# Two attention layers of a float32 Perceiver stack on one core: denominators turned and summed on VectorE, late keys, and 32-column stationary operands in the latent attention

## The chip, the cores and the metric

The kernel runs on 1 core of one Trainium2 chip. The metric is the device time of one execution in microseconds (us), lower is better. All arithmetic is float32; where a product needs the speed of the round mode (fp32r), an operand is split into a high and a low part and three matmuls are added.

## The reference, cut to what matters

Six blocks follow each other on 128 tokens of width 512, each with a layer norm ahead and a residual behind: cross attention (32 heads, 4 key heads, 2048 context tokens and the 128 latents, 17 tiles of 128 keys), latent attention, a mixture of three experts, a second cross attention (32 heads, 8 key heads, 16 tiles), a state space block, and a gated linear layer.

```python
# cross attention, both layers
q = norm(x) @ Wq ; k = ctx @ Wk ; v = ctx @ Wv
p = softmax(q @ k.T / sqrt(128))
x = x + (p @ v) @ Wo
# latent attention: 32 heads, one latent of width 32 shared by all heads
a = rms(norm(x) @ [Wq_a, Wkv_a]) ; c = a[:, kv latent]
p = softmax(causal(q_h @ k_h.T)) ; out = sum over h of ((p_h @ c) @ Wv_h) @ Wo_h
```

## The kernel before, in words

Nothing is scheduled by a compiler: every engine runs instructions in the order in which the program writes them, and waits on counted semaphores. TensorE writes to eight PSUM banks.

**Cross attention.** The 32 heads are done in eight groups (g) of four, so that a matmul has 512 columns. `attention_plan` writes one list of steps, and each engine walks it and picks its own. In the loop of group g, the probabilities of g are used while the scores of group h = g + 1 are made. Step i of it holds, for tile i of the keys: `EXP` (ScalarE), `SUB` of the next tile's maximum (VectorE, line 961), `PV` (TensorE, line 756, the product with the values), `SUM` (GpSimd, line 995: `total` += probabilities), and for tile i - DELAY of the next group `S` (TensorE, lines 483 to 485, three matmuls), `KEEP` (ScalarE) and `MAX` (VectorE, line 945). DELAY is 2. Where the next group has new keys (three of the loops of layer 0, all seven with a next group in layer 1), a chunk `K` of the projection is put into steps 0, 4, 8, 12 (and 16), and its eviction `KOUT` (ScalarE line 821 or 825 to `k_hi`, VectorE line 860 or 920 to `k_lo`) at the end of that step; new values (`V`, `VOUT`) likewise.

Between two loops stands `boundary(g, h)`: the query projection `QA`, `QB`, `QC` of the group after (line 685), `HOLD` (the unnormalised output of g to SBUF), `TURN` and `NEG` (the maxima of h across partitions: four transposes, line 737, and a reduction, line 953), `QCOL` (the queries out of PSUM, line 897 or 899), `COLS` (the denominators of g: `total` as stationary operand, one column of ones moving, line 545), `INV` (reciprocal), `ROW` (the maxima spread over the partitions, line 744), and the first two of four output projections `WO` (line 775), whose results `XADD` (line 975) scales by `INV` and adds to x. `QA`, `K`, `V`, `TURN` and `WO` take the three work banks 5, 6, 7 in turn, and wait until the bank's last reader is done.

The last group has no next group. GpSimd sums its tiles 0 to 10 (`POOL_TILES` is 11); for the others TensorE makes column sums (`COL`, line 545) behind each `PV`.

**Latent attention.** For each head, `products` multiplies `m_wvpad` (the value weights, 32 columns that stand at 32j of 128, the rest zero; j is the head's place in its quad of four) by `m_wo`; four heads of a quad add up in one bank, and `product` (ScalarE, line 1172) evicts it. Heads are spread over the PE program one to three at a time. `latents` (line 1114) does the same with `m_cpad`, four copies of the latent with zeros around. GpSimd clears and fills both (`mla_pool_weights`, `mla_pool`). The loop over eight quads n makes queries (1086, 1076, 1077), scores (1094), turned probabilities (1103), latents (1114) and projections (1121).

Of the kernel before, what the change touches and what calls it, by code (L numbers as in the profile page):

```python
# [83 lines left out]
DELAY = 2  # L84
POOL_TILES = 11


def attention_plan(layer, tiles, per_kv, per_pair):
# [15 lines left out]
    def boundary(g, h, leftover):  # L104
# [41 lines left out]
    for g in range(GROUPS):  # L146
# [5 lines left out]
        for i in range(tiles + DELAY):  # L152
            k = i - DELAY
# [31 lines left out]
            plan += evictions  # L185
# [16 lines left out]
    "COL": {},  # L202
# [23 lines left out]
    "COLS": {"e_cols": 1},  # L226
    "INV": {"e_inv": 1},
# [23 lines left out]
    "pool_steps": [("m_cleared", 2), ("m_spread", 6), ("m_cpad_clear", 1), ("m_cpad_ready", 4)],  # L251
# [11 lines left out]
def build(nc, a, out):  # L263
# [15 lines left out]
    with ExitStack() as ctx:  # L279
# [70 lines left out]
        m_cpad = place("m_cpad", [TOK, 4, P])  # L350
        m_u = place("m_u", [P, 8, TOK])
        m_wvpad = place("m_wvpad", [P, NHEAD, P], at=k_base)
# [188 lines left out]

        def column_sums(pe, g, rows_of, start, stop):

            for h in range(4):
                mm = pe.matmul(banks[:, OUT_BANKS[(g + 1) % 2], h:h + 1], rows_of[:, h * P:(h + 1) * P], ones[:, 0:1],  # L545
                               start=start and h == 0, stop=stop and h == 3)
            return mm

        class Cross:
# [104 lines left out]
            def pe(self, pe):  # L654
# [15 lines left out]
                def visit(e, t):  # L670
# [76 lines left out]
                    elif kind == "PV":  # L747
# [5 lines left out]
                        if tile == 0 and g:  # L753
                            pe.wait_ge(self.sem("e_inv"), t.at("e_inv"))
# [4 lines left out]
                    elif kind == "COL":  # L759
                        g, tile = e[1:]  # L760
                        if tile == POOL_TILES:
                            pe.wait_ge(self.sem("held"), t.at("held"))
                        column_sums(pe, g, scores[:, self.unit(e) % SLOTS, :], tile == POOL_TILES, False)
                    elif kind == "COLS":
                        g = e[1]
                        pe.wait_ge(self.sem("sums"), t.at("sums"))
                        if g:
                            pe.wait_ge(self.sem("held"), t.at("held", 1))
                        column_sums(pe, g, total, g < GROUPS - 1, True).then_inc(self.sem("e_cols"), 1)
# [88 lines left out]
            def dve(self, dve, early=None):  # L858
# [3 lines left out]
                def visit(e, t):  # L862
# [92 lines left out]
                    elif kind == "SUB":  # L955
# [5 lines left out]
                        nc.vector.tensor_tensor(s, s, banks[:, MAX_BANK, :], ALU.add).then_inc(self.sem("subs"), 1)  # L961
                    elif kind == "INV":
                        g = e[1]
                        dve.wait_ge(self.sem("e_cols"), t.at("e_cols"))
                        nc.vector.reciprocal(stat[:, 4:8], banks[:, OUT_BANKS[(g + 1) % 2], 0:4]
                                             ).then_inc(self.sem("e_inv"), 1)
# [16 lines left out]
            def pool(self, pool):  # L983
                def visit(e, t):
                    if e[0] == "SUM":
# [3 lines left out]
                        if e[2] == 0:  # L989
                            if e[1]:  # L990
                                pool.wait_ge(self.sem("e_cols"), t.at("e_cols"))
# [56 lines left out]
        def mla_pe(pe):  # L1048
            done = [0]

            def products(count):

                for h in range(done[0], done[0] + count):
                    q = h // 4
                    if h % 4 == 0 and q >= 2:
                        pe.wait_ge(*reach("m_w2_ready", q - 1))
# [3 lines left out]
                done[0] += count  # L1060
# [45 lines left out]
            def latents(n):  # L1106

                pe.wait_ge(*reach("m_pT_ready", n + 1))
                if n == 0:
                    pe.wait_ge(*reach("m_cpad_ready", 4))  # L1110
                else:
# [4 lines left out]
                mm.then_inc(sem("m_u_full"), 1)  # L1116
# [8 lines left out]
            pe.wait_ge(*reach("m_spread", 6))  # L1125
            absorbed(0)
            products(1)
# [10 lines left out]
            absorbed(1)  # L1138
            products(3)
# [3 lines left out]
            products(1)  # L1143
            q_up(0)
            products(2)
            for n in range(QUADS + 2):
# [6 lines left out]
                if n < QUADS - 2:  # L1153
                    products(2)
# [6 lines left out]
                if n < QUADS - 2:  # L1161
                    products(2)

        def mla_act(act):
# [18 lines left out]
            ln_act(act, 1)  # L1183
            act.wait_ge(*reach("m_latent", 1))
# [960 lines left out]
```

## Time and profile before

| | us |
|---|---|
| median of 3 runs | 1249.29 (1248.72 to 1253.49) |
| the profiled execution's own time | 1249.61 |
| its span | 1247.8 |
| TensorE busy in the span | 1187.6 (95%) |
| VectorE, ScalarE, GpSimd busy | 728.7, 603.4, 446.5 |
| granted TensorE clock, mean | 0.986 |
| layer 0, from the first boundary to the last group's | 70 to 378 |
| latent attention | 404 to 482 |
| layer 1, the same part | 563 to 951 |

TensorE is busy nearly all the time, so the table alone says little of what a change is worth. It has to be read stage by stage: where TensorE stands still, for whom, and which of its instructions could be fewer.

### The profile page before, as it was taken

What the parts mean: (1) busy time and instruction counts of PE and PEld (TensorE: products, weight loads), DVE (VectorE), ACT (ScalarE), POOL (GpSimd) and SP (SyncE); (2) the same over time, 40 slices, a digit from 0 to 9 for tenths busy, and PEclk for the clock granted to TensorE, in tenths of its full rate; (3) what the DMA queues carried; (4) which work ended last, traced back from release to release, by engine and by line L of the source; (5) the groups of instructions that cost most, each with busy time, mean ns of one, the idle gap of its engine ahead of it and who ended that gap; (6) DMA issues with size and microseconds to landing.
All of it is one profiled execution on the core that took longest, in us unless ns stands there. A gap on an engine that the chain in (4) does not pass through costs nothing.

```text
span 1247.8 us, 17243 instructions
## 1 busy us (share of the span) xinstructions
PE 1187.6 (95%) x6016; PEld 878.0 (70%) x6016; DVE 728.7 (58%) x1352; ACT 603.4 (48%) x1219; POOL 446.5 (36%) x367
## 2 busy tenths in 40 slices
PE   7999999999999997999999999999999888999996
PEld 6966767866755666697777678777865677878772
DVE  5376574366585442346554755565466468777782
ACT  4364463454563343235433533353345268878761
POOL 0054463344466000004332523243246026565650
PEclk9999999999999999999999999999999899999997
DMA  8012112022015627201101120211017269888800
GB/s 281 1 35 76 33 61 68 1 68 68 9 35 176 186 84 255 68 9 51 60 18 59 40 71 1 77 52 42 10 34 278 78 223 328 292 304 293 291 34 9
DMA packets 73424, 129.73 MB, mean 104 GB/s; under 512 B 6632, under 2 KB 17131, under 8 KB 73084
## 3 DMA queue, kind: packets, MB, share of 16 engines
q1 hardware_dynamic: 73340, 128.63, 31.2%
q8 instruction: 50, 0.82, 0.3%
q14 instruction: 34, 0.28, 0.1%
HBM read 128.29 MB, written 0.33 MB: 103 GB/s over the span
## 4 chain that ended last, share of the span: by engine, by line
PE 89%; DVE 5%; ACT 3%; issue 2%; DMA 0%; POOL 0%; SPq 0%; POOLq 0%; DVEq 0%; ACTq 0%
PE banks L756 18%; PE banks L483 13%; PE banks L484 12%; PE banks L485 12%; PE banks L685 4%; PE banks L775 4%; PE banks L1537 4%; PE banks L1597 4%; PE banks L1058 2%; PE banks L1577 2%; PE banks L545 2%; PE banks L1562 1%; PE banks L1563 1%; PE banks L1567 1%; DVE s_conv L1830 1%
## 5 line engine op out<-in xcount | busy, mean ns | idle before, releaser
L995 POOL TENSOR_TENSOR total<-total,scores 128x512 f32<-128x512 f32 x237 | 306.7, 1294 | 266.8 <-ACT scores L847 253.9
L945 DVE TENSOR_TENSOR top<-top,banks 128x512 f32<-128x512 f32 x248 | 170.1, 686 | 232.2 <-ACT scores L842 230.9
L842 ACT ACTIVATE scores<-banks 128x512 f32<-128x512 f32 x264 | 157.1, 595 | 272.3 <-PE banks L485 269.4
L756 PE MATMUL banks<-scores,values 128*128 128x512 f32 x528 | 267.9, 594 | 2.6 <-ACT scores L847 2.6
L847 ACT ACTIVATE scores<-scores 128x512 f32<-128x512 f32 x264 | 165.2, 629 | 60.1 <-DVE scores L961 57.1
L961 DVE TENSOR_TENSOR scores<-scores,banks 128x512 f32<-128x512 f32 x264 | 176.8, 679 | 4.6 <-PE banks L744 4.6
L483 PE MATMUL banks<-q_hi,k_hi 128*128 128x512 f32 x264 | 161.8, 613 | 8.5 <-issue 6.6
L483 PE MATMUL banks<-wv_hi,ctx_hi 128*128 128x256 f32 x392 | 124.0, 316 | 0.0
L756 PEld LDWEIGHTS banks<-scores,values 128*128 128x128 f32 x528 | 98.0, 188 | 36.8 <-ACT scores L847 11.0
L1774 POOL TENSOR_TENSOR gate_lo<-s_w,gate_hi 128x512 fp32r<-128x512 f32 x64 | 93.3, 1489 | 68.0 <-ACT gate_hi L1717 68.0
L485 PE MATMUL banks<-wv_hi,ctx_lo 128*128 128x256 f32 x392 | 110.9, 283 | 0.0
L484 PE MATMUL banks<-wv_lo,ctx_hi 128*128 128x256 f32 x392 | 110.8, 283 | 0.0
L483 PE MATMUL banks<-ctx_hi,wk_hi 128*128 128x512 f32 (+1 forms) x208 | 97.5, 469 | 8.1 <-DVE ctx_lo L526 8.1
L484 PE MATMUL banks<-q_lo,k_hi 128*128 128x512 f32 x264 | 104.2, 395 | 0.0
L485 PE MATMUL banks<-q_hi,k_lo 128*128 128x512 f32 x264 | 103.4, 392 | 0.0
L992 POOL COPY total<-scores 128x512 f32<-128x512 f32 x16 | 9.8, 611 | 248.7 <-ACT scores L847 248.7
L483 PEld LDWEIGHTS banks<-q_hi,k_hi 128*128 128x128 f32 x264 | 49.9, 189 | 64.1 <-issue 53.1
L1537 PE MATMUL banks<-xlnT,s_w 128*128 128x128 f32 x640 | 78.3, 283 | 4.9 <-DVE s_conv L1830 4.9
L483 PEld LDWEIGHTS banks<-wv_hi,ctx_hi 128*128 128x128 f32 x392 | 75.0, 191 | 8.4 <-issue 6.7
L484 PEld LDWEIGHTS banks<-wv_lo,ctx_hi 128*128 128x128 f32 x392 | 75.0, 191 | 8.3 <-issue 7.7
L484 PE MATMUL banks<-ctx_lo,wk_hi 128*128 128x512 f32 (+1 forms) x208 | 80.6, 388 | 0.0
L485 PE MATMUL banks<-ctx_hi,wk_lo 128*128 128x512 f32 (+1 forms) x208 | 80.6, 387 | 0.0
(266 smaller groups left out, 1957.9 us busy)
## 6 DMA issues: line engine op xcount, KB each, us to landing
s_w<-s_in SPq DMA_DIRECT2D x36, 1024.0 KB, 5.8
ring<-Wq SPq DMA_DIRECT2D x64, 256.0 KB, 4.2
ring<-Wo SPq DMA_DIRECT2D x64, 256.0 KB, 2.8
s_w<-s_out SPq DMA_DIRECT2D x16, 1024.0 KB, 5.5
m_wo<-m_wo SPq DMA_DIRECT2D x32, 256.0 KB, 3.0
s_acum<-acum_rows SPq DMA_DIRECT2D x16, 512.0 KB, 6.1
e_w<-e_w SPq DMA_DIRECT2D x6, 1024.0 KB, 9.5
ring<-Wk SPq DMA_DIRECT2D x12, 256.0 KB, 3.5
```

What stands on the lines that cost most here:

```text
L483: pe.matmul(dst, w_hi, m_hi, start=start and n == 0, stop=False)
L484: pe.matmul(dst, w_hi, m_lo, start=False, stop=False)
L485: mm = pe.matmul(dst, w_lo, m_hi, start=False, stop=stop and n == len(pairs) - 1)
L685: mm = pe.matmul(dst[:, h * P:(h + 1) * P], w[c][:, h * P:(h + 1) * P], xlnT[:, c, :], start=(c == 0), stop=(c == 3))
L756: pe.matmul(banks[:, OUT_BANKS[g % 2], :], values[:, tile, kv * P:(kv + 1) * P], scores[:, u % SLOTS, :], start=(tile == 0), stop=(tile == ...
L842: nc.scalar.activation(scores[:, u % SLOTS, :], banks[:, u % SCORE_BANKS, :], ACT.Copy).then_inc(self.sem("s_kept"), 1)
L847: nc.scalar.activation(s, s, ACT.Exp).then_inc(self.sem("exps"), 1)
L945: ins = nc.vector.tensor_tensor(top[:], top[:], s, ALU.max)
L961: nc.vector.tensor_tensor(s, s, banks[:, MAX_BANK, :], ALU.add).then_inc(self.sem("subs"), 1)
L995: ins = nc.gpsimd.tensor_tensor(total[:], total[:], s, ALU.add)
L1537: mm = pe.matmul(banks[:, 3 + m % 2, t * P:(t + 1) * P], w[:, c, t * P:(t + 1) * P], xlnT[:, c, :], start=(c == 0), stop=(c == 3))
L1774: ins = nc.gpsimd.tensor_tensor(gate_lo[:, c, :], s_w[:, n % NSLOT, c, :], gate_hi[:, c, :].bitcast(F32), ALU.subtract)
```

## The change

1. **Denominators.** `COLS` becomes `SUMT` and moves ahead of `TURN`: `total` is transposed (four transposes), and `INV` on VectorE is now a reduction of that bank and a reciprocal. `SUMT` takes a work bank.
2. **The last group.** `POOL_TILES` becomes 12. The `COL` steps are gone; VectorE adds the later tiles into bank 0 (`ACC`), then GpSimd's total (`TOTAL`) and the last tile (`ALL`).
3. **Late tiles.** In loops with new keys the scores stand three steps behind, not two, and what step 0 would have evicted (`KOUT` 0) is put behind the exponential and the subtraction of step 1.
4. **Latent attention.** The stationary operands are the bare 32 columns (`m_wvc`, a slice of `m_a`), and each matmul writes 32 partitions of the bank. The padded tiles and GpSimd's work on them are gone. `products` goes by whole quads: four quads stand ahead of the loop, the other four at the end of its steps 0 to 3.

```diff
-DELAY = 2
-POOL_TILES = 11
+POOL_TILES = 12
@@ boundary
         o += ([("HOLD", g)] if old else []) + leftover
+        o += [("SUMT", g), ("INV", g)] if old else []
         o += [("TURN", h), ("NEG", h)]
         o += [("QB", h + 1), ("QC", h + 1), ("QCOL", h + 1)] if more else []
-        o += [("COLS", g), ("INV", g)] if old else []
         o += [("ROW", h)]
@@ loop of a group
-        for i in range(tiles + DELAY):
-            k = i - DELAY
+        delay = 3 if new_keys else 2
+        for i in range(tiles + delay):
+            k = i - delay
...
+            if i == 1:
+                plan += held_back
+            if not ahead and POOL_TILES + 1 < i < tiles:
+                plan += [("ACC", g, i - 1)]
+            if not ahead and i == tiles:
+                plan += [("TOTAL", g)]
...
-                plan += [] if ahead or i <= POOL_TILES else [("COL", g, i - 1)]
...
-            plan += [("HOLD", g), ("COLS", g), ("INV", g)]
-            plan += [e for j in range(4) for e in (("WO", g, j), ("XADD", g, j))]
+            plan += [("HOLD", g), ("ALL", g), ("WO", g, 0), ("SUMT", g), ("INV", g), ("XADD", g, 0)]
+            plan += [e for j in range(1, 4) for e in (("WO", g, j), ("XADD", g, j))]
@@ TensorE, SUMT
+                        dst = bank_for(self.work_bank(t), "e_sum", t.at("e_sum") + 1)
...
+                        for h in range(4):
+                            mm = pe.transpose(dst[:, h * P:(h + 1) * P],
+                                              (total if g < GROUPS - 1 else top)[:, h * P:(h + 1) * P], ident)
@@ latent attention, products and latents
-                    pe.matmul(banks[:, PRODUCT_BANK[q % 2], :], m_wvpad[:, h, :], m_wo[:, h % WO_SLOTS, :],
-                              start=(h % 4 == 0), stop=(h % 4 == 3)).then_inc(sem("m_wo_used"), 1)
+                    pe.matmul(banks[32 * j:32 * j + 32, PRODUCT_BANK[q % 2], :], m_wvc[:, h, :], m_wo[:, h % WO_SLOTS, :],
+                              start=True, stop=True).then_inc(sem("m_wo_used"), 1)
...
-                    mm = pe.matmul(banks[:, 0, 0:P], m_cpad[:, j, :], m_pT[:, n % 2, j * P:(j + 1) * P],
-                                   start=(j == 0), stop=(j == 3))
+                    pe.matmul(banks[32 * j:32 * j + 32, 0, 0:P], m_a[:, 192:224], m_pT[:, n % 2, j * P:(j + 1) * P],
+                              start=True, stop=True).then_inc(sem("m_u_full"), 1)
@@ latent attention, the loop
-                if n < QUADS - 2:
-                    products(2)
...
-                if n < QUADS - 2:
-                    products(2)
+                if n < QUADS - 4:
+                    products(n + 4)
```

Because `SUMT` takes a turn of the three work banks, the first `WO` of a boundary now gets the bank that `QA` to `QC` wrote, and has to wait for `QCOL`; before, it got the third bank, and the second `WO` got that of the queries.

TensorE's queue at a boundary of layer 0 (here after group 2), before. `xlnT,ring` are `QA` and then `QB` with `QC`, `const,top` is `TURN`, `const,total` the denominators, `const,stat` is `ROW`, `ring,heads` are two `WO`, `ctx_hi,wk_hi` begins the first chunk of keys:

```order
L685 MATMUL banks<-xlnT,ring 128x128 x8
L737 MATMUL banks<-const,top 128x128 x4
L685 MATMUL banks<-xlnT,ring 128x128 x8
L545 MATMUL banks<-const,total 128x1 x4
L744 MATMUL banks<-const,stat 128x128 x4
L775 MATMUL banks<-ring,heads 128x512 x2
L483 MATMUL banks<-ctx_hi,wk_hi 128x512
```

The same place in the changed kernel (its own line numbers: 687 queries, 769 `SUMT`, 739 `TURN`, 746 `ROW`, 777 `WO`, 492 a chunk's first matmul):

```order
L687 MATMUL banks<-xlnT,ring 128x128 x8
L769 MATMUL banks<-const,total 128x128 x4
L739 MATMUL banks<-const,top 128x128 x4
L687 MATMUL banks<-xlnT,ring 128x128 x8
L746 MATMUL banks<-const,stat 128x128 x4
L777 MATMUL banks<-ring,heads 128x512 x2
L492 MATMUL banks<-ctx_hi,wk_hi 128x512
```

The denominators moved from behind the queries to ahead of `TURN`, and `ROW` now stands directly behind the queries.

TensorE's queue in one step of the latent attention's loop (n = 2), before. 1086 queries, 1076 and 1077 the next queries' projection, 1058 heads of `products`, 1094 scores, 1121 projection, 1103 turned probabilities, 1114 latents:

```order
L1086 MATMUL banks<-const,m_q 96x128 x4
L1076 MATMUL banks<-m_wqpe,m_aT 128x256
L1077 MATMUL banks<-m_wabs,m_aT 128x128
L1058 MATMUL banks<-m_wo,m_wvpad 128x512 x2
L1094 MATMUL banks<-m_aT,m_qT 128x128 x4
L1121 MATMUL banks<-m_w_85,m_u 128x512
L1103 MATMUL banks<-const,m_p 128x128 x4
L1058 MATMUL banks<-m_wo,m_wvpad 128x512 x2
L1114 MATMUL banks<-m_pT,m_cpad 128x128 x4
```

The same step in the changed kernel (1110 queries, 1100 and 1101 projection, 1118 scores, 1142, 1127, 1083 `products`, 1136 latents):

```order
L1110 MATMUL banks<-const,m_q 96x128 x4
L1100 MATMUL banks<-m_wqpe,m_aT 128x256
L1101 MATMUL banks<-m_wabs,m_aT 128x128
L1118 MATMUL banks<-m_aT,m_qT 128x128 x4
L1142 MATMUL banks<-m_w_83,m_u 128x512
L1127 MATMUL banks<-const,m_p 128x128 x4
L1083 MATMUL banks<-m_wo,m_wvc 32x512 x4
L1136 MATMUL banks<-m_pT,m_a 32x128 x4
```

The four heads now stand in one piece at the end of the step, and from step 4 on there are none.

VectorE's queue at the end of layer 0 in the changed kernel (963 `SUB`, 975 `ACC`, 980 `TOTAL`, 986 `ALL`, 990 and 993 `INV`, 1002 `XADD`); before, eleven `SUB`, a reciprocal and four `XADD` stood here:

```order
L963 TENSOR_TENSOR scores<-scores,banks 128x512 x10
L975 TENSOR_TENSOR banks<-scores 128x512
L963 TENSOR_TENSOR scores<-scores,banks 128x512
L975 TENSOR_TENSOR banks<-scores,banks 128x512 x2
L980 TENSOR_TENSOR banks<-total,banks 128x512
L986 TENSOR_TENSOR top<-scores,banks 128x512
L990 TENSOR_REDUCE stat<-banks 128x4
L993 RECIPROCAL stat<-stat 128x4
L1002 SCALAR_TENSOR_TENSOR x<-banks,stat,x 128x512 x4
```

Five additions of 128x512, a reduction and a reciprocal now stand between the last exponentials and `XADD`.

## Rows read from the trace of the kernel before

**Rows 1.** The page, the chain that ended last, by engine.
```profile
PE 89%; DVE 5%; ACT 3%; issue 2%; DMA 0%; POOL 0%; SPq 0%; POOLq 0%; DVEq 0%; ACTq 0%
```

**Rows 2.** Windows: stretch, us, busy PE, PEld, DVE, ACT, POOL; clock, DMA.
```profile
404.00:482.00 78.00, 71.19 (x355) 47.00 (x353) 36.62 (x107) 33.29 (x114) 1.91 (x6) 1.00 0.54 174
```

**Rows 3.** Waits in 563 to 951 (layer 1): who, total us, times, longest.
```profile
PE banks L483 <- issue: 4.8, 7, 0.8
```

**Rows 4.** The same view of 70 to 378 (layer 0).
```profile
PE banks L483 <- issue: 1.8, 3, 0.6
```

**Rows 5.** Timeline, layer 1, boundary and first step: start, us, engine, line.
```profile
609.12 0.95 PE L545 MATMUL banks<-const,total 128*128 128x1 f32 x8
609.32 0.69 DVE L899 SCALAR_TENSOR_TENSOR rows<-banks,bias_q 128x512 f32<-128x512 f32 x1 [1.10 <-PE banks L685]
609.93 0.63 PE L744 MATMUL banks<-const,stat 128*128 128x128 f32 x4
...
614.86 1.02 PE L756 MATMUL banks<-scores,values 128*128 128x512 f32 x2
...
615.78 0.75 DVE L920 SCALAR_TENSOR_TENSOR k_lo<-banks,bias_k,k_hi 128x512 fp32r<-128x512 f32 x1 [3.30 <-ACT k_hi L825]
...
616.94 0.39 PE L484 MATMUL banks<-q_lo,k_hi 128*128 128x512 f32 x1
```

**Rows 6.** Timeline, PE, an undisturbed `PV` and the scores behind it.
```profile
110.77 1.02 PE L756 MATMUL banks<-scores,values 128*128 128x512 f32 x2
...
111.85 0.40 PE L484 MATMUL banks<-q_lo,k_hi 128*128 128x512 f32 x1
```

**Rows 7.** Timeline, the last group of layer 0.
```profile
379.79 14.03 POOL L995 TENSOR_TENSOR total<-total,scores 128x512 f32<-128x512 f32 x10
...
391.81 0.95 PE L545 MATMUL banks<-const,scores 128*128 128x1 f32 x8
...
400.76 0.60 ACT L852 ACTIVATE heads<-banks 128x512 f32<-128x512 f32 x1 [8.29 <-PE banks L756]
...
404.30 2.52 DVE L975 SCALAR_TENSOR_TENSOR x<-banks,stat,x 128x512 f32<-128x512 f32 x3
```

**Rows 8.** Timeline, the last group of layer 1.
```profile
975.81 3.40 DVE L975 SCALAR_TENSOR_TENSOR x<-banks,stat,x 128x512 f32<-128x512 f32 x4 [0.79 <-PE banks L775]
```

**Rows 9.** Chain by time, ahead of the latent loop: start, us, what.
```profile
410.46 0.86 PE banks L1058 x2
...
414.66 2.63 PE banks L1058 x6
...
422.65 1.72 PE banks L1058 x4
```

**Rows 10.** The same chain in the loop.
```profile
424.37 0.89 PE banks L1094 x8
...
436.55 0.89 PE banks L1094 x8
437.44 0.86 PE banks L1121 x2
438.30 0.44 PE banks L1103 x4
438.74 1.72 PE banks L1058 x4
440.46 0.89 PE banks L1114 x8
...
444.16 0.89 PE banks L1094 x8
```

**Rows 11.** The same chain, scores of the last two quads, without `products`.
```profile
465.30 1.16 PE banks L1094 x8
...
470.73 1.16 PE banks L1094 x8
```

**Rows 12.** The chain in the expert block: a matmul of one row.
```profile
503.13 1.05 PE banks L1357 x2
```

More of the change, by code:

```diff
@@ L201 @@
     "TURNED": {},
-    "COL": {},
+    "ACC": {"e_sum": 1},
+    "TOTAL": {"e_sum": 1},
+    "ALL": {"e_sum": 1},
     "WK": {"wk_hi": 1, "wk_lo": 1},
@@ L225 @@
     "HOLD": {"held": 1},
-    "COLS": {"e_cols": 1},
-    "INV": {"e_inv": 1},
+    "SUMT": {"work": 1, "e_turned": 1},
+    "INV": {"e_sum": 1, "e_inv": 1},
     "WO": {"work": 1, "wo_part": 1},
@@ L540, in flat @@
             return ap.rearrange("p h n -> p (h n)")
[L542 to L547, printed above, removed]
         class Cross:
@@ L752, in visit @@
                             pe.wait_ge(self.sem("v_out"), value_done[tile // 2])
-                        if tile == 0 and g:
-                            pe.wait_ge(self.sem("e_inv"), t.at("e_inv"))
+                        if tile == 0 and g > 1:
+                            pe.wait_ge(self.sem("held"), self.before.get("held", 0) + g - 1)
                         kv = g // self.per_kv % 2
@@ L961, in visit @@
                         nc.vector.tensor_tensor(s, s, banks[:, MAX_BANK, :], ALU.add).then_inc(self.sem("subs"), 1)
-                    elif kind == "INV":
[L963 to L966, printed above, removed]
+                    elif kind == "SUMT":
+                        self.sum_bank = bank
+                    elif kind == "ACC":
+                        u = self.unit(e)
+                        dve.wait_ge(self.sem("exps"), self.before.get("exps", 0) + u + 1)
+                        if e[2] == POOL_TILES + 1:
+                            dve.wait_ge(self.sem("s_max"), t.at("s_max"))
+                            other = scores[:, (u - 1) % SLOTS, :]
+                        else:
+                            dve.wait_ge(self.sem("e_sum"), t.at("e_sum"))
+                            other = banks[:, 0, :]
+                        nc.vector.tensor_tensor(banks[:, 0, :], scores[:, u % SLOTS, :], other, ALU.add
+                                                ).then_inc(self.sem("e_sum"), 1)
+                    elif kind == "TOTAL":
+                        dve.wait_ge(self.sem("e_sum"), t.at("e_sum"))
+                        dve.wait_ge(self.sem("sums"), t.at("sums"))
+                        nc.vector.tensor_tensor(banks[:, 0, :], total[:], banks[:, 0, :], ALU.add
+                                                ).then_inc(self.sem("e_sum"), 1)
+                    elif kind == "ALL":
+                        last = GROUPS * self.tiles - 1
+                        dve.wait_ge(self.sem("e_sum"), t.at("e_sum"))
+                        dve.wait_ge(self.sem("exps"), self.before.get("exps", 0) + last + 1)
+                        nc.vector.tensor_tensor(top[:], scores[:, last % SLOTS, :], banks[:, 0, :], ALU.add
+                                                ).then_inc(self.sem("e_sum"), 1)
+                    elif kind == "INV":
+                        dve.wait_ge(self.sem("e_turned"), t.at("e_turned"))
+                        nc.vector.tensor_reduce(stat[:, 4:8], self.sum_bank.rearrange("p (h n) -> p h n", h=4), AX.X,
+                                                ALU.add).then_inc(self.sem("e_sum"), 1)
+                        dve.wait_ge(self.sem("e_sum"), t.at("e_sum") + 1)
+                        nc.vector.reciprocal(stat[:, 4:8], stat[:, 4:8]).then_inc(self.sem("e_inv"), 1)
@@ L1048, in mla_pe, with products @@
         def mla_pe(pe):
[L1049 to L1056, printed above, removed]
+            def products(q):
+                if q >= 2:
+                    pe.wait_ge(*reach("m_w2_ready", q - 1))
+                for j in range(4):
+                    h = 4 * q + j
                     pe.wait_ge(sem(f"m_wo_in{h % WO_SLOTS}"), 16 * (h // WO_SLOTS + 1))
-                    pe.matmul(banks[:, PRODUCT_BANK[q % 2], :], m_wvpad[:, h, :], m_wo[:, h % WO_SLOTS, :],
-                              start=(h % 4 == 0), stop=(h % 4 == 3)).then_inc(sem("m_wo_used"), 1)
-                done[0] += count
+                    pe.matmul(banks[32 * j:32 * j + 32, PRODUCT_BANK[q % 2], :], m_wvc[:, h, :], m_wo[:, h % WO_SLOTS, :],
+                              start=True, stop=True).then_inc(sem("m_wo_used"), 1)
             def absorbed(half):
@@ L1138, in mla_pe @@
             absorbed(1)
+            products(2)
             products(3)
@@ L1183, in mla_act @@
             ln_act(act, 1)
+            act.wait_ge(*reach("m_wa_in", 96))
+            product(0)
+            product(1)
             act.wait_ge(*reach("m_latent", 1))
```

69 lines of the change are left out of this document (25 added, 44 removed).

## The prediction

> **What bounds the kernel now.** The chain that ended last lies on TensorE for 89% of the span [rows 1], so the first question for each edit is what it takes from or gives to TensorE's queue, and where TensorE stands still. I read the waits of each layer, then the timeline around the waits, then the chain in the latent attention. The waits show that TensorE stops in front of scores (L483) seven times in layer 1 and three times in layer 0 [rows 3, 4]; seven and three are the numbers of loops with new keys. Undisturbed, the second matmul of the scores starts 1.08 us behind the start of the `PV` before it [rows 6]; in a loop with new keys of layer 1 it starts 616.94 - 614.86 = 2.08 us behind it [rows 5]. The first scores need the first chunk's `k_lo`, which ends at 616.53 and can't start before the chunk is done; one `PV` of 0.86 us does not cover it. In the latent attention TensorE is busy 71.2 of 78 us [rows 2], and a step of its loop takes 444.16 - 436.55 = 7.61 us, of which two pairs of heads are 3.44 [rows 10].
>
> **Late tiles.** One more `PV` now stands ahead of the first scores: 1.72 us of cover. `k_lo` is ready 616.53 - 614.86 = 1.67 us behind the chunk [rows 5], because the eviction queues behind nothing that is late (exponential and subtraction of step 1 run while the chunk is computed). The stall is 1.00 us in layer 1. In three of its loops a value step also comes between, and all of it goes; in three more I leave 0.14 for the release. In the first loop the exponentials themselves are late and would now stand ahead of the eviction: I take 0.15. Layer 0's waits are shorter, 0.6 against 0.8 at the longest [rows 3, 4], so 0.85 each. Sum: 3 x 1.00 + 3 x 0.86 + 0.15 + 3 x 0.85 = 8.3 us saved. At the loop's end two score steps now stand together. The second needs a bank whose `KEEP` and `MAX` end, by my estimate, about 1.8 us after the earlier scores (two passes over the bank of some 0.7 [rows 5] and the drain), and `PV` and one score step are 0.86 + 0.69 plus the last matmul's 0.23, the same; nothing is added.
>
> **Denominators turned.** Eight column records (609.12 to 609.93, 0.84 us) become four transposes, 0.44 us by the same operation on other data [rows 5, 10]. On TensorE alone that is 0.4 us in each of 12 boundaries. But `WO` now takes the bank of the queries. Counted from the end of `QC` (609.12), `WO` could start before at 609.93 + 0.44 = 610.37, 1.25 us later. Now `QC` ends 0.44 later, `ROW` is done 0.44 after it (0.88), but `QCOL` ends 0.20 + 0.69 after `QC`, that is at 0.44 + 0.89 + 0.03 = 1.36 [rows 5]. So the saving turns into a wait on VectorE, and each boundary is 0.1 us longer: 1.2 us lost. `INV` adds a reduction of 0.69 and a reciprocal of 0.18 ahead of `NEG`; the maxima are then ready about 1.8 us after `TURN` began, `QB` and `QC` cover 2.2, so it costs nothing where they stand. In front of the last group there are no queries, and `NEG` is 0.2 late, once in each layer.
>
> **The last group.** Before, five `COL` of 0.89 us stand ahead of `HOLD` (400.76) in layer 0, one `COL` and `COLS` behind it, and x ends at 404.30 + 2.52 = 406.82 [rows 7]. Now `HOLD` starts at 400.76 - 5 x 0.88 + 0.2 = 396.6 and the first `WO` at 397.2. GpSimd's twelfth tile ends at 393.82 + 0.2 + 1.40 = 395.4 (its ten took 14.03), `TOTAL` and `ALL` at 0.7 each give 396.9, under the cover of that `WO`. `SUMT` 398.1 to 398.5, 0.2 for the release, reduction 0.7, reciprocal 0.2: `XADD` starts at 399.7 and ends at 400.45. The third `WO` waits for that bank, and I put 1.14 us between its start and its `XADD` (0.86, the last matmul's drain and the release); the fourth follows 0.86 later: x ends at 403.3, 3.5 us earlier. Layer 1 has one tile fewer, so `HOLD` waits for one `COL` less: by the same steps x ends at 976.55, where it now ends at 979.21 [rows 8], 2.65 us earlier. If GpSimd were slower, every 1 us of it is on this path.
>
> **The latent attention.** No row shows a matmul of 32 columns, nor two in different column groups. A head is two records of 0.43 us (two heads are 1.72) [rows 10]. Bounds of a quad: nothing overlaps, 8 x 0.43 = 3.44, as all rows of this shape run; or four heads run side by side, 0.86. I take the value between: a head's second record must follow its first, and the next head's first may go beside it, so a quad is 5 x 0.43 = 2.15 us. That is my judgement and the largest unknown here. Each block also changes the shape of the array's use: a matmul of one row takes 1.05 us where two records are 0.86 [rows 12], so 0.2 us, and I count it into and out of each block. By the Trainium skill (TensorEngine Tiling, Key Properties) a change of tiling mode drains TensorE, while a change of tile within the mode does not; that agrees with the 0.19. By the Trainium skill (TensorE: Matmul & The Clock Gate, Part 3) matmuls in different column groups run at once and end in order; no row here shows it.
>
> Ahead of the loop, against x's 3.5 us: four heads instead of one stand before the turned norm (+0.4 behind x); `products(1)` is 2.15 + 0.4 where one head was 0.86 (+1.65); eight heads, 4.3 + 0.4, stand where three took 2.63 (+2.05); a 0.69 us eviction of the fourth quad comes ahead of `m_aT` (+0.3 net); and two heads, 1.72, no longer stand ahead of the first scores (-1.5, rest is latency) [rows 9]. The first scores start 3.5 - 2.9 = 0.6 us earlier.
>
> In the loop, seven steps take 470.73 - 424.37 = 46.4 us [rows 10, 11]. Without `products` a step is 470.73 - 465.30 = 5.43 [rows 11], and that is ScalarE and VectorE in turn (eviction, mask, maximum, four exponentials), so it is the floor: 5.5, and 5.9 with an eviction of a product. Steps 2 and 3 are bound by TensorE: scores 0.89, projection 0.86, transposes 0.44, quad 2.15 + 0.4, latents 0.56, queries 0.44 and their eviction 0.85 make 6.6. Sum: 5.5 + 5.9 + 2 x 6.6 + 3 x 5.45 = 40.95, 5.45 less. The latents of the last quad save 0.3. Together the stretch from the last group to the experts is 0.6 + 5.45 + 0.3 = 6.35 shorter, the 3.5 of layer 0 included. The removed work of GpSimd (1.91 us of it in this stretch [rows 2]) was hidden. Loads of `m_wo` start 4 us earlier with `HOLD`'s wait; before the loop sixteen heads must have landed, which I take as hidden.
>
> **Sum.** -8.3 + 1.2 - 2.65 - 6.35 = -16.1 us. The profiled execution took 1249.61 us, close to the median of 1249.29; that makes 1233.5, and I say 1233.
>
> **Rivals.**
> - *No overlap of column groups.* Ahead of the loop a quad costs 1.3 us more on the path four times (+5.2), in the loop steps become 6.0, 7.35, 8.2, 8.2 and three of 5.45, 46.1 in all (+5.15). Total 1243.5. For it: every row of this shape runs at 0.43; against it: the outputs stand in separate partitions.
> - *Full overlap*: quads of 0.86. Four quads ahead of the loop save 4.2 more, the loop becomes 5.5 + 3 x 5.9 + 3 x 5.45 = 39.5 (1.4 more): 1227.9. For it: the eight records of a quad write four separate sets of partitions; against it: no two records of any row here run side by side. The rule of concurrent column groups in the Trainium skill (TensorE: Matmul & The Clock Gate, Part 3) would allow it.
> - *The late tiles only move the stall.* If `k_lo` is kept waiting by an `XADD` or a `SUB` on VectorE (0.7 to 0.8 each, as the other operations of 128x512 [rows 5, 8]), the 8.3 us stay: 1241.5. For it: VectorE is the releaser; against: its queue is empty for 3.3 us ahead of `k_lo` [rows 5].
> - *Slower: each change of column group drains.* Nothing overlaps and each of the 64 small matmuls pays a change; at 0.2 us [rows 12] it is 12.8 us on top of 1243.5, some 1256. It decides from 0.1 us (no change) and is over +0.5% from 0.2. Against it: the four heads use one shape throughout. The Trainium skill's TensorEngine Tiling, Key Properties, speaks against it too.
>
> **How the numbers follow.** Staggered overlap 0.42, full overlap 0.18, none 0.2, stall moved 0.12, drains 0.08. 0.5%, about what a measurement of this kernel tells from no change, is 6.2 us: 1243.1. The first two are faster (0.60), the stall moved mostly (0.10), none lies on the line (0.10 and 0.10). Faster 0.80, same 0.12, slower 0.08. The range takes in full overlap and none: 1226 to 1244.
>
> **What would show it.** In the trace after: the second score matmul of a new-key loop about 1.95 us behind the first of two `PV` with no idle time; `WO` at a boundary waiting for `rows`; x of layer 0 some 3.5 us after `HOLD` plus `WO`; four heads of `products` starting over 2.15 us; steps of 5.5 to 6.6 us in the latent loop. A quad of 3.4 or 0.9 us makes the prediction wrong on its own, by +10 or -5.5.

## The result, and the profile after

| | before | changed |
|---|---|---|
| median, us | 1251.39 (4 runs, 1248.72 to 1253.96) | 1239.95 (4 runs, 1238.14 to 1241.13) |
| ratio, 95% interval | | 0.9902 (0.9884 to 0.9919) |
| the profiled execution: time, span | 1249.61, 1247.8 | 1239.20, 1237.4 |
| mean granted clock of it | 0.986 | 0.979 |
| TensorE busy | 1187.6 (95%) | 1158.6 (94%) |

The kernel is 1.0% faster. In the profiled executions, 10.4 us went. I compare the start of the same instruction in both traces, stage by stage; the last column is what the prediction had.

| stage | moved by, us | predicted |
|---|---|---|
| first loads | +0.2 | 0 |
| layer 0 to its last group | -0.9 | -1.95 |
| last group of layer 0, up to x | -3.3 | -3.5 |
| latent attention up to the experts | -4.8 | -2.85 |
| experts (not changed) | +1.0 | 0 |
| layer 1 to its last group | -2.7 | -5.15 |
| last group of layer 1, up to x | -2.4 | -2.65 |
| state space and last block (not changed) | +2.5 | 0 |

**The chain.** TensorE holds 85% of the chain that ended last, where it was 89% [rows 1]; ScalarE gained two points, VectorE, GpSimd and the loads one each.

```profile
PE 85%; DVE 6%; ACT 5%; issue 2%; DMA 1%; POOL 1%; SPq 0%; POOLq 0%; DVEq 0%; ACTq 0%
```

**Waits of TensorE in layer 1** (555 to 945 us; who waits for whom, total us, times, longest). The seven waits of the first scores [rows 3] are gone. Two others stand there: the first `WO` waits for `QCOL` six times (and its operand load for 0.6 us), and a value chunk waits for `XADD` three times.

```profile
PE banks L777 <- DVE rows L901: 2.1, 6, 0.3
PE banks L492 <- DVE x L1002: 1.5, 3, 0.5
...
PEld banks L777 <- DVE rows L901: 3.5, 6, 0.6
```

**Timeline of the same boundary and first steps as [rows 5].** 746 is `ROW`, 901 `QCOL`, 777 `WO`, 758 the two `PV` (four records), 922 `k_lo`, 1002 `XADD`, 492 the value chunk.

```profile
601.50 0.60 PE L746 MATMUL banks<-const,stat 128*128 128x128 f32 x4
...
601.71 0.69 DVE L901 SCALAR_TENSOR_TENSOR rows<-banks,bias_q 128x512 f32<-128x512 f32 x1 [0.73 <-PE banks L687]
...
602.45 1.99 PE L777 MATMUL banks<-ring,heads 128*128 128x512 f32 x4 [0.35 <-DVE rows L901]
...
607.02 1.88 PE L758 MATMUL banks<-scores,values 128*128 128x512 f32 x4
...
607.94 0.75 DVE L922 SCALAR_TENSOR_TENSOR k_lo<-banks,bias_k,k_hi 128x512 fp32r<-128x512 f32 x1 [2.96 <-ACT k_hi L827]
...
608.61 0.74 DVE L1002 SCALAR_TENSOR_TENSOR x<-banks,stat,x 128x512 f32<-128x512 f32 x1
...
609.40 0.39 PE L492 MATMUL banks<-wv_hi,ctx_hi 128*128 128x256 f32 x1 [0.51 <-DVE x L1002]
```

`QCOL` ends at 602.40 and `WO` starts at 602.45, though `ROW` took its last matmul at 601.83. `k_lo` ends at 608.69, before the second `PV` is over, as predicted. But `XADD` 0 stands behind it and ends at 609.35, and the value chunk starts 0.05 later.

**Chain ahead of the latent loop** (start, us, what; it answers to [rows 9]). Four heads take 1.12 us with the last matmul's end, and the chain then hangs on a load of `m_wo` for 5.56 us.

```profile
406.52 1.12 PE banks L1083 x8
...
408.60 5.56 DMA m_wo<-m_wo
414.16 0.04 issue
414.20 1.06 PE banks L1083 x2
415.26 0.02 issue
415.29 0.69 ACT m_w L1191
...
416.81 1.09 PE banks L1100 x2
```

**Chain in the latent loop** (answers to [rows 10]). A step is 440.22 - 434.33 = 5.89 us, where it was 7.61, and ScalarE has taken `products`' place; from the fifth step on it is 5.32.

```profile
434.33 1.16 PE banks L1118 x8
435.49 0.86 PE banks L1142 x2
436.35 0.45 PE banks L1127 x4
436.80 0.02 issue
436.83 0.60 ACT m_pT L1236
```

**Windows** (stretch, us, busy PE, PEld, DVE, ACT, POOL; granted clock, DMA share, GB/s). TensorE is busy for 55.25 of 78 us in the latent attention, 71.19 before [rows 2]. The four rows below the cut are the longest stretches in which the clock is at its half level (1.2 of 2.4 GHz); 1007 to 1011 and 1024 to 1028 us are at half as well:

```profile
396.00:474.00 78.00, 55.25 (x362) 34.70 (x362) 38.58 (x113) 32.30 (x115) 3.02 (x5) 0.94 0.55 188
...
417.00:424.00 7.00, 5.03 (x20) 4.33 (x19) 2.36 (x11) 1.15 (x3) 0.00 (x0) 0.51 0.41 154
471.00:482.00 11.00, 6.61 (x30) 6.04 (x30) 2.97 (x9) 1.32 (x3) 0.55 (x1) 0.53 0.97 302
969.00:981.00 12.00, 11.01 (x51) 9.90 (x52) 5.24 (x14) 3.47 (x8) 1.27 (x1) 0.57 0.28 93
1215.00:1233.00 18.00, 14.34 (x29) 6.97 (x29) 2.56 (x7) 2.42 (x6) 0.00 (x0) 0.53 0.00 0
```

Before, the same places had less of it, but for the last block, and the latent attention had none:

```profile
485.00:489.00 4.00, 3.49 (x18) 3.49 (x19) 0.13 (x1) 0.46 (x1) 0.00 (x0) 0.57 0.97 301
1225.00:1243.00 18.00, 13.65 (x28) 6.81 (x29) 2.87 (x9) 2.42 (x6) 0.28 (x1) 0.53 0.00 1
982.00:991.00 9.00, 8.12 (x37) 7.01 (x38) 2.95 (x8) 3.46 (x7) 0.78 (x1) 0.62 0.38 124
```

### The profile page after: what moved, and what is told of

Same layout as the page of the kernel before. It is cut to its first block, busy times and chain, and to the rows that moved or that the text cites. A ratio compares the mean times of both kernels' runs of the same rounds, so it can differ in the third digit from the quotient of the medians.

```text
span 1237.4 us, 16967 instructions
## 1 busy us (share of the span) xinstructions
PE 1158.6 (94%) x5864; PEld 850.7 (69%) x5864; DVE 744.7 (60%) x1377; ACT 602.6 (49%) x1219; POOL 445.1 (36%) x359
## 4 chain that ended last, share of the span: by engine, by line
PE 85%; DVE 6%; ACT 5%; issue 2%; DMA 1%; POOL 1%; SPq 0%; POOLq 0%; DVEq 0%; ACTq 0%
PE banks L758 17%; PE banks L492 13%; PE banks L493 12%; PE banks L494 12%; PE banks L1546 5%; PE banks L777 4%; PE banks L687 4%; PE banks L1606 4%; PE banks L1586 2%; PE banks L1571 1%; PE banks L1572 1%; PE banks L1576 1%; PE banks L1346 1%; DVE s_conv L1839 1%; PE banks L1363 1%
## 5 line engine op out<-in xcount | busy, mean ns | idle before, releaser
L1022 POOL TENSOR_TENSOR total<-total,scores 128x512 f32<-128x512 f32 x239 | 311.1, 1302 | 258.0 <-ACT scores L849 245.1
L758 PE MATMUL banks<-scores,values 128*128 128x512 f32 x528 | 264.0, 592 | 2.5 <-ACT scores L849 2.5
L492 PE MATMUL banks<-q_hi,k_hi 128*128 128x512 f32 x264 | 164.5, 623 | 1.8 <-DVE q_lo L862 1.1
L1546 PEld LDWEIGHTS banks<-xlnT,s_w 128*128 128x128 f32 x640 | 75.8, 198 | 6.3 <-issue 6.3
```

The lines of the kernel that those rows point to most:

```text
L492: pe.matmul(dst, w_hi, m_hi, start=start and n == 0, stop=False)
L758: pe.matmul(banks[:, OUT_BANKS[g % 2], :], values[:, tile, kv * P:(kv + 1) * P], scores[:, u % SLOTS, :], start=(tile == 0), stop=(tile == ...
L1022: ins = nc.gpsimd.tensor_tensor(total[:], total[:], s, ALU.add)
L1546: mm = pe.matmul(banks[:, 3 + m % 2, t * P:(t + 1) * P], w[:, c, t * P:(t + 1) * P], xlnT[:, c, :], start=(c == 0), stop=(c == 3))
```

## The experiments

All ratios are to the kernel before, run on the same chip. "After" is the changed kernel, ratio 0.9902.

### The two halves apart, and the late tiles alone

The first is before with parts 1 to 3 of the change and the old `products` and `latents`; the second is before with part 4 alone; the third has, of all the diff, only the late tiles, of which these lines are the core:

```diff
+        delay = 3 if new_keys else 2
+            if i == 1:
+                plan += held_back
+            if i:
+                plan += evictions
+            else:
+                held_back = evictions
```

> The kernel before with the changes of the two cross attentions alone (denominators, last group, late tiles); the latent attention is that of before. Theory, every term is local and the trace of the changed kernel shows it: layer 0 up to the last group 0.9 us less, its last group 3.3, layer 1 up to the last group 2.7, its last group 2.4, together 9.3; and the state space block 2.5 us longer, because TensorE's clock is at its half level for longer there. Sum 6.8 us less than before, ratio 0.9945. Rival: the longer stretch at half clock behind layer 1 comes from the latent attention's change, then it is absent here and the ratio is 0.9925.

Measured: 0.9923 (0.9911 to 0.9935), which is the rival's 0.9925. From first queries to last group, each layer moved by what the theory said (-0.9, -2.7), and the state space block was as long as before (+0.0). The last groups gained less than the 3.3 and 2.4 in this trace, 1.6 and 1.1, because a stretch at half clock fell into each; its execution was the slowest of the six (1244.08 us, median 1241.68).

```profile
377.00:381.00 4.00, 4.00 (x9) 1.88 (x10) 3.29 (x6) 2.10 (x4) 1.88 (x2) 0.57 1.02 294
947.00:951.00 4.00, 4.00 (x9) 1.70 (x8) 3.72 (x6) 2.37 (x4) 2.02 (x3) 0.57 1.05 388
```

That the longer half clock in the state space block comes from the latent attention is still not shown. With the late tiles alone, and the old latent attention, that block and the last one are 3.0 us longer than before; with the whole change and one tile less for GpSimd (below) they are as long as before. Where the half clock falls differs from one trace to the next, so a stage that no edit touches can move by 2 to 3 us.

> The kernel before with the changes of the latent attention alone. Theory: quads of four bare operands take 0.88 us; the four quads ahead of the loop wait for m_wo, whose loads start at the last product with the values. From there to the end of x there are 6.1 us here and 7.3 in the changed kernel, so the wait for the sixteenth head is about 1.2 us longer than its 1.3. The stretch from x to layer 1 was 3.8 us shorter in the changed kernel, here some 2.7: ratio 0.9978. Rival: the loads don't bound it and the whole 3.8 stand, 0.997; or more than 5 us, if the half clock at 417 us comes from the shorter last group.

Measured: 0.9985 (0.9973 to 0.9998), a smaller gain than the expected 0.9978, which the interval still takes in. In the trace the last scores stand 4.9 us earlier than before. Then the clock was at half through all the experts, and 3.2 of the 4.9 were given back there. Layer 1's last group gave back 1.7 and the last blocks 2.5, also with half clock. This execution took 1252.05 us, 2.9 more than the median of its runs, so the amounts are those of one trace; that the earlier scores hardly shorten the kernel is what the ratio shows:

```profile
471.00:488.00 17.00, 11.45 (x44) 7.49 (x43) 3.37 (x10) 2.19 (x5) 0.55 (x1) 0.50 0.62 201
```

> The kernel before with the late tiles alone: three steps of delay in loops with new keys and the first eviction behind step 1. Theory: where values follow, the first value chunk now waits for XADD 0, which stands behind k_lo on VectorE, because the chunk gets the bank of the first WO with SUMT or without it. So the four loops with values save 0.2 us each, five of the six others 1.0, the first of layer 1 0.2: 6.2 us less, ratio 0.995. Rival: the wait comes from the turn of the work banks that SUMT takes; without SUMT the four loops save their 1.0 too, 9.4 us less, ratio 0.9925.

Measured: 0.9979 (0.9971 to 0.9987). In the trace the loops with values save 0.2 us each, the others of layer 1 0.6, those of layer 0 1.0: some 4.7 us by terms, where the ratio is worth 2.6. (A loop is counted here with the boundary ahead of it.) The 0.4 us by which the others of layer 1 fall short of 1.0 stand in that boundary. There `TURN` (line 743 here) waits for the last `MAX` (line 951): four times from 555 to 960 us, where the kernel before waits once. In the changed kernel `SUMT` stands ahead of `TURN`, and only one such wait is left. Of the rest, the profiled execution, the slowest of twelve, shows two stretches at half clock at the end of layer 0, and 3.0 us more in the last two blocks, which the trace of before lacks. The rival falls: with the old denominators the same value chunk waits for the same `XADD` (line 981 here):

```profile
PE banks L743 <- DVE top L951: 2.2, 4, 1.5
...
730.91 0.74 DVE L981 SCALAR_TENSOR_TENSOR x<-banks,stat,x 128x512 f32<-128x512 f32 x1
...
731.71 0.38 PE L489 MATMUL banks<-wv_hi,ctx_hi 128*128 128x256 f32 x1 [0.51 <-DVE x L981]
```

### Scores ahead of the value chunk

```diff
-                plan += fill
+                if new_keys and i == 3:
+                    behind = fill
+                else:
+                    plan += fill
...
-                plan += [("S", h, k)]
+                plan += [("S", h, k)] + behind
```

> The changed kernel, but in step 3 of a loop with new keys the first scores stand ahead of the first value chunk, not behind it. Theory: the scores find k_lo ready after two PV and their three matmuls cover the wait for XADD 0: three loops of layer 1 save 0.8 us more, the one of layer 0 0.7, 3.1 us less than the changed kernel, no wait of the value chunk is left. Rival: the wait only moves, to the second scores or to the value chunk behind the first, and the time stays within 0.5 us of the changed kernel.

Measured: 0.9864 (0.9848 to 0.9880). Each of the four loops is 0.64 us shorter, 2.6 in all, where 3.1 were expected; the remainder of the 4.7 us between the ratios is in the first loads and the clock. The scores start at 608.17, 1.77 us behind the first `PV` at 606.40, and the value chunk behind them waits for nothing:

```profile
608.17 0.47 PE L496 MATMUL banks<-q_hi,k_hi 128*128 128x512 f32 x1
...
608.95 0.28 PE L496 MATMUL banks<-wv_hi,ctx_hi 128*128 128x256 f32 x1
```

### Denominators ahead of the queries

```diff
-        o = [("QA", h + 1)] if more else []
+        o = [("SUMT", g), ("INV", g)] if old else []
+        o += [("QA", h + 1)] if more else []
...
-        o += [("SUMT", g), ("INV", g)] if old else []
```

> The changed kernel, but at a boundary SUMT and INV stand ahead of QA, not behind it. The turn of the work banks then gives the first WO the bank of SUMT, which VectorE has read long before, and the second WO that of the queries. Theory: in the changed kernel the first WO starts 0.51 us behind the end of ROW, because its bank is the queries' and QCOL has to read it; the wait and the 0.6 us that each of 12 boundaries is too long go, 7.1 us less than the changed kernel. Rival: the wait is for the held outputs or the weights, or the second WO waits in its place: within 1 us of the changed kernel.

Measured: 0.9822 (0.9809 to 0.9836). Each of the 12 boundaries is 0.56 to 0.64 us shorter, 6.9 in all, so the wait for the bank is shown. The two ratios are 10 us apart; of the other 3 the trace shows 1.1 in the first loads and 2.4 in the state space and last block (less half clock), which the edit doesn't touch. `WO` now starts 0.44 behind the start of `ROW`, where it was 0.95:

```profile
598.94 0.60 PE L746 MATMUL banks<-const,stat 128*128 128x128 f32 x4
599.38 1.88 PE L777 MATMUL banks<-ring,heads 128*128 128x512 f32 x4
```

### The fourth quad behind the first queries

```diff
             products(2)
-            products(3)
...
             q_up(0)
+            products(3)
```

> The changed kernel, but the fourth quad of products stands behind the transposes of the latents and the first q_up, not ahead of them, and ScalarE evicts it behind its part of the first queries. Theory: the quad's last head waits until 414.2 us for its load and holds up the transposes, whose input is ready at 412.8; without it the first scores start 2.6 us earlier or more, and the stretch to layer 1 is shorter by as much. Rival: the time goes back to a longer stretch at half clock, and the kernel is within 1 us of the changed one.

Measured: 0.9864 (0.9851 to 0.9878). From x to the first scores there are 15.6 us, 19.6 before the edit, and no load is left in the chain: the transposes of the latents follow VectorE at once. That is 2.6 us up to `q_up`, as expected. The other 1.4 are the clock's. `q_up` runs at full clock here, 0.70 us where it took 1.09, and from it to the first scores there are 4.19 us where there were 5.62; the run with the latent attention alone, which keeps the old order, has 4.19 too:

```profile
414.04 0.11 DVE m_a L1255
...
415.62 0.70 PE banks L1100 x2
```

### One tile less for GpSimd

```diff
-POOL_TILES = 12
+POOL_TILES = 11
```

> The changed kernel with POOL_TILES 11, so that VectorE adds one tile more of the last group and GpSimd one less. Theory: in layer 1 GpSimd's last sum ends at 959.4 us and the chain to x hangs on it; it ends 1.3 earlier and VectorE is 0.7 busier, so x of layer 1 ends some 1.0 us earlier behind HOLD of the group before, and layer 0, where WO covers the sums, gains nothing. Rival: VectorE is the later one then, and x is as late or later.

Measured: 0.9870 (0.9857 to 0.9883); between the same places 0.4 us in layer 1 and 0.3 in layer 0. The expected 1.0 was too much: once GpSimd is early, TensorE's own products are next, and the chain goes through `PV`, `WO`, `SUMT`. The rest of the ratio's 4 us is clock: 2.5 in the state space and last block and 1.0 in the latent attention, which the edit doesn't touch.

```profile
949.03 8.85 PE banks L758 x20
...
958.61 1.10 PE banks L777 x2
959.71 0.45 PE banks L769 x4
```

### Four heads in one column group

```diff
-pe.matmul(banks[32 * j:32 * j + 32, PRODUCT_BANK[q % 2], :], ...
+pe.matmul(banks[0:32, PRODUCT_BANK[q % 2], :], ...
```

> The changed kernel, but all four heads of a quad of products write the same 32 partitions, so the products of three heads in four are lost. Theory: the four matmuls of a quad run side by side because they stand in different column groups; here they can't, a quad takes 8 x 0.43 = 3.44 us instead of 0.88, and the first scores and the first steps of the loop are later by up to 2.6 us for each quad that isn't covered, in all some 8 us more. Rival: it is the narrow operand that makes a matmul cheap, wherever it stands; then a quad stays at 0.9 us.

Measured, one run: 1249.76 us, 10 more than the changed kernel's median where some 8 were expected. Counted from x of layer 0, the first scores are 6.0 and the fifth 11.5 us later than in the changed kernel. A quad takes 440.16 - 0.12 - 436.61 = 3.43 us (chain by time; the 0.12 is a `latents` record in it), eight records of 0.43. The narrow operand alone gives nothing; the 0.88 comes with the four column groups (the edit changes the column group and the partitions written together, so the two aren't told apart).

```profile
436.61 2.83 PE banks L1083 x7
439.44 0.12 PE banks L1136 x5
439.57 0.59 PE banks L1083
```

### Fillers: is the half clock idle time's?

```diff
+        def filler(pe, bank, count, width=512):
+            for _ in range(count):
+                pe.matmul(banks[:, bank, 0:width], ident, const[:, 0:width], start=True, stop=True)
...
+            filler(pe, {2: 5, 4: 1, 5: 1}[n], {2: 4, 4: 5, 5: 4}[n])
             ln_pe_turn(pe, n)
```

> The changed kernel with matmuls of constants whose result nobody reads, put where TensorE stands still: ahead of the four turned norms behind the cross attentions, the latent attention, layer 1 and the state space block (2, 4, 5, 4 of 0.86 us each), one in each step of the latent loop from the fifth on, and one or a half in gaps behind the norms. Theory: the half clock comes where TensorE has stood still for a while, so most of the 51 us of it in the changed kernel go. The last block has 14.9 us of TensorE work at half clock, which would take 7 less; the state space block some 4, the experts 1, the latent attention 2: some 14 us less than the changed kernel. Rival 1: idle time has nothing to do with it, the half clock stays where it is and the time is within 1 us of the changed kernel or longer by what the fillers delay. Rival 2: the chip owes a share of half clock and takes it elsewhere, so the mean clock stays 0.977 and the half clock moves into the cross attentions.

Measured: 0.9809 (0.9796 to 0.9823), 12 us less than after where 14 were expected, mean clock 0.990. Experts -2.4, state space block -2.8, last block -5.2, latent attention -0.9, but the last group of layer 1 +1.3. The stretches that stood at 0.53, 0.57 and 0.53 (the third window here is the last block):

```profile
471.00:482.00 11.00, 10.75 (x75) 8.62 (x74) 3.73 (x14) 4.02 (x10) 0.55 (x1) 1.00 0.88 300
969.00:981.00 12.00, 10.02 (x84) 9.38 (x83) 8.65 (x26) 5.45 (x14) 1.26 (x1) 1.00 0.60 195
1209.00:1223.00 14.00, 12.65 (x38) 5.49 (x36) 2.93 (x10) 2.41 (x6) 0.18 (x1) 0.88 0.00 1
```

Rival 1 falls. Of rival 2 a small part is true: one new stretch at half clock stands in the last group of layer 1, where TensorE is busy all the time, and costs the 1.3 us. The mean clock rose from 0.979 to 0.990, so on the whole the rival falls.

```profile
937.00:941.00 4.00, 4.00 (x8) 1.71 (x7) 3.51 (x6) 2.29 (x4) 1.94 (x3) 0.57 1.05 384
```

> The kernel before with the same fillers ahead of the norms and in the last block, without those in the latent loop, where its TensorE is busy. It tells what the change is worth when the clock is kept. Theory: the change is worth 13.9 us by its own terms (12.9 at the start of the state space block and 1.0 given back among the experts) and some 3 to 4 of them are lost to half clock; before loses less to it, so the fillers save it less, 5 in the last block and 2 to 3 elsewhere, not 11.6. Time 1243 us, and the changed kernel with fillers is 14 to 16 us below it. Rival: the fillers save both kernels the same, 1240 us, and the change is worth 11.6 us at any clock.

Measured: 0.9951 (0.9933 to 0.9968), median 1245.52. The time was expected at 1243. Before gains 6 us from fillers, after 12, so the rival, that both gain the same, falls. With them the changed kernel is 1245.52 - 1227.69 = 17.8 us below the one before, without them some 12. With fillers both mean clocks are nearly the same (0.992 and 0.990 in the profiled executions). So 5 to 6 us of the change's worth were lost to half clock, more than the 3 to 4 expected. One thing differs between the two: the changed kernel has fillers in the latent loop too.

### All repairs, and all with fillers

The four repairs above together (scores, denominators, fourth quad, GpSimd's tile), and in the last group

```diff
-("HOLD", g), ("ALL", g), ("WO", g, 0), ("SUMT", g), ("INV", g), ("XADD", g, 0)
+("HOLD", g), ("ALL", g), ("SUMT", g), ("INV", g), ("WO", g, 0), ("XADD", g, 0)
```

> The changed kernel with all repairs together: scores ahead of the first value chunk, SUMT ahead of QA, the fourth quad behind q_up, POOL_TILES 11, and in the last group SUMT and INV ahead of the first WO. Theory, the terms add: 2.6 and 6.8 and 4.0 and 0.7 us as the single runs showed between the same places, and 1.2 to 1.6 in each of two last groups for the last repair, since there x waits for the denominators: 17 us less than the changed kernel, ratio 0.976. Rival: gains that only shorten TensorE's work come back as a longer stretch at half clock, and 4 us or more of them are missing.

Measured: 0.9782 (0.9764 to 0.9800), 15 us below after where 17 were expected. Layer 0's last group is 2.0 us shorter, and the loops and boundaries of both layers are as in the single runs (3.9 and 5.7 us shorter, where those add up to 3.7 and 5.6). Layer 1's last group is only 0.3 shorter, with a stretch at half clock in it; in the run with the fillers below it is 1.9. From x of layer 0 to the last scores 1.1 us went, not the 4.2 of the fourth quad's own run. Two stretches at half clock stand there (from 407.6 and from 424.6 us, 3.4 each); whether they are all of it is not shown. The clock was at half through all the experts, which cost 2.4 more:

```profile
929.00:934.00 5.00, 5.00 (x11) 2.28 (x12) 4.39 (x7) 2.46 (x5) 2.73 (x3) 0.66 1.04 387
458.00:476.00 18.00, 11.92 (x45) 7.95 (x46) 3.84 (x11) 2.67 (x8) 0.55 (x1) 0.53 0.59 190
```

> All repairs and the fillers. Theory: repairs and fillers add, 31 us less than the changed kernel, ratio 0.965. Rival 1 of the fillers: as with the repairs alone.

Measured: 0.9703 (0.9689 to 0.9717), median 1214.63. It is the fastest of these kernels, 37 us below before. The 31 us below after became 25. Repairs alone gave 15 and fillers alone 12, so 4 of the 6 were already missing in these two runs: the last block gained 5, not 7, and the half clock that the changed kernel shows at 417 us is still there. The fillers don't keep the clock everywhere.

## Why the prediction came out as it did

The time, 1239.95, lies inside the range and 7 us above the value. Part of that is luck: the range reached from full overlap to none, and several steps missed, in both directions. The likeliest case for the column groups was wrong, and the time by itself lies nearer to the 1241.5 of the moved stall than to the 1227.9 of full overlap, which is what the trace shows. Also, the sum started from 1249.61, an execution of before with a high clock; over the result's four runs the median of before is 1251.39, so the change is worth 11.4 to 12.3 us (by medians and by the ratio) where 16.1 were forecast.

- **Late tiles, -8.3, measured -6.2.** The mechanism held where only scores follow: 1.0 to 1.05 us in three loops of layer 1 and 0.97 in two of layer 0. The step that failed is "in three of its loops a value step also comes between, and all of it goes". With three steps of delay the value chunk stands ahead of the first scores, its bank is the first `WO`'s, and `XADD` 0 now queues behind `k_lo`. Those four loops save 0.2 each, and so does the first loop of layer 1, where 0.15 were expected. The prediction asked who waits for `k_lo`, and not who waits for what stands behind it. The late tiles alone, and the scores ahead of the value chunk, show it.
- **Boundaries, +1.2, measured +2.5.** Right in kind: `WO` waits for `QCOL`. The start of `WO` came 0.1 us later, as the sum had it. What it left out is another 0.1 each. The operand load of `WO` used to run while `ROW` did; now it starts only when the bank is free, together with `WO` (602.45), and the second record of `WO` stands 0.53 behind the first and not 0.43. The sum also took 0.84 us for the column records, which its row gives as 0.81. With the denominators ahead of the queries the loss of 0.2 becomes a gain of 0.4.
- **Last groups, -3.5 and -2.65, measured -3.3 and -2.4.** Right; in layer 1 GpSimd's last sum (ends 959.40) was on the chain, as the condition in the text said.
- **Staggered overlap, 2.15 us a quad, measured 0.88.** This was the likeliest case, and it was wrong: the step "a head's second record must follow its first, and the next head's first may go beside it" lets heads overlap in pairs only. Full overlap, given 0.18, is what happens. The four first records start within 20 ns of each other and the four second ones 0.45 later. By the Trainium skill (TensorE: Matmul & The Clock Gate, Part 3) matmuls in different column groups run at once; the trace agrees, with 0.88 against the 3.43 of the run with one column group. At a change between 32 and 128 columns two starts stand 0.20 us apart instead of 0.11 (the record behind adds 0.02 to 0.04), so it costs some 0.1 and not 0.2. By the Trainium skill (TensorEngine Tiling, Key Properties) a change of tiling mode drains TensorE, which fits the sign. With 0.9 us quads the loop is 39.6 us, the 39.5 of that rival.
- **Loads of `m_wo`, "which I take as hidden".** They aren't: the sixteenth head lands at 414.2 and holds the chain for 1.3 us, and TensorE idles. With full overlap the first scores should have come 0.6 + 4.2 = 4.8 us earlier; counted from the start of layer 0's last group, they came 1.1 earlier. Putting the fourth quad behind the first queries gives 4.0 us back, 2.6 of them from this wait and the order behind it, and 1.4 from the clock at 417 us.
- **The clock, not in the sum.** The prediction read the granted clock of one execution (0.986) and kept it. 1.0 us among the experts, 2.5 behind layer 1 and 1.4 in the 417 to 424 stretch are the half clock's. Which part of the change brings the 2.5 stays open.

The errors that cost (late tiles 2.1, boundaries 1.3, last groups 0.5, clock 3.5) outweigh the one that gave (the latent attention up to the experts, 2), so the value was 6 to 7 us too low. The rival of a stall only moved came true for four of ten loops, but not by its mechanism. `k_lo` is not kept waiting; the value chunk is, for the `XADD` behind `k_lo`. Two rivals' totals, given as 1241.5 and 1243.5, were added slightly low: 1233.5 + 8.3 is 1241.8, and 1233.5 + 5.2 + 5.15 is 1243.9.

## What to carry to other kernels

When a matmul's wait is covered by moving another operation forward on VectorE, look at what then queues behind that operation, and which bank its readers release: here four loops lost 0.8 us each, and putting the scores ahead of the value chunk got 0.64 of it back. Where a change takes work from TensorE around stretches in which it already waits, expect part of the gain to return as half clock, and look at the clock of several executions, since one can be a lucky one. Four narrow matmuls that add nothing up can go to four column groups for the price of one, if their operands have landed.

## What the runs showed of the hardware

- Matmuls of constants with no reader, in places where TensorE waits, made the kernel before 6 us faster and the changed one 12. In the changed kernel the clock fell at 417 us, behind waits in which TensorE stood still for 0.7 us (up to 414.20) and 1.2 us (up to 416.81). The Trainium skill (TensorE: Matmul & The Clock Gate, Part 1) says that the throttled state is the default and activity releases it; the runs with fillers agree, since their mean clock is 0.990 to 0.992 where it was 0.979 and 0.986.
- The same kernel before ran from 1248.65 to 1255.09 us over the runs here, and its mean granted clock was 0.986 in the fastest and 0.980 in the slowest. The profiled one was of the fast end.
- Four float32 matmuls of 32 columns in four column groups take 0.88 us together (128x512 moving), in one group 3.43.
